# A gated cross-attention block on one core: early statistics by quads, four slots for normalized x1, another order on every engine

## The diff under test

The small statistics of pairs 2 to 7 are finished for two pairs at a time (one negated mean, one variance plus epsilon and one power for both), where each pair had its own; the aggregation is a function of its own. The normalized x1, its f16 high and low parts and their transposes have four slots instead of two. The last pair but one is stored whole from SyncE's queue, and the last pair's two column pieces are stored with all partitions, one from SyncE's queue and one from ScalarE's, where both queues stored half the partitions of everything. The loads are issued in another order, without the wait for the third x load, and the instructions of TensorE, ScalarE, VectorE and GpSimd stand in another order. Elsewhere in the diff, `u % 2` becomes `u % SLOTS`, and the waits on slots follow it.

```diff
--- before.py
+++ after.py
@@ -37,6 +37,7 @@
     CTX_PARTS = [(0, 1), (1, 4), (4, 8)]
     KEY_GROUPS = CTX_PARTS
     VALUE_GROUPS = [(0, 2), (2, 4), (4, 6), (6, 8)]
+    SLOTS = 4
...
@@ -139,8 +141,8 @@
         gates_loaded = sem("gates_loaded")
         signs_loaded = sem("signs_loaded")
         stored = sem("stored")
-        hi_landed = [sem(f"hi_landed{k}") for k in range(2)]
-        lo_landed = [sem(f"lo_landed{k}") for k in range(2)]
+        hi_landed = [sem(f"hi_landed{k}") for k in range(SLOTS)]
+        lo_landed = [sem(f"lo_landed{k}") for k in range(SLOTS)]
 
         zeros_set = sem("zeros_set")
...
+        def first_part(t):
+            return t if t < 2 else t // 2 + 1
+
+        def first_pairs(k):
+            return slice(k, k + 1) if k < 2 else slice(2 * k - 2, 2 * k)
+
...
@@ -206,13 +214,11 @@
             else:
                 engine.wait_ge(up_ready, t + 1 - sum(p < t for p in POOL_PAIRS))
 
-        def store_last(engine, p):
-
-            engine.wait_ge(out_ready, LAST)
-            engine.dma_start(out_results[halves[p], LAST - 1, :], x_all[halves[p], LAST - 1, :]).then_inc(stored, 16)
-            for k, (cols, _) in enumerate(last_halves):
-                engine.wait_ge(out_ready, LAST + 1 + k)
-                engine.dma_start(out_results[halves[p], LAST, cols], x_all[halves[p], LAST, cols]).then_inc(stored, 16)
+        def store_piece(engine, k):
+
+            cols = last_halves[k][0]
+            engine.wait_ge(out_ready, LAST + 1 + k)
+            engine.dma_start(out_results[:, LAST, cols], x_all[:, LAST, cols]).then_inc(stored, 16)
 
         @block.sync
         def _(sp):
...
@@ -237,14 +243,18 @@
 
             def turn_hi(u):
 
-                if u >= 2:
-                    sp.wait_ge(ffn_made, u - 1)
+                k = u % SLOTS
+                if u >= SLOTS:
+                    sp.wait_ge(ffn_made, u - SLOTS + 1)
                 sp.wait_ge(hi_ready, u + 1)
-                sp.dma_start_transpose(turned_hi[:, u % 2, :, :], flat_hi[:, u % 2, :]).then_inc(hi_landed[u % 2], 16)
+                sp.dma_start_transpose(turned_hi[:, k, :, :], flat_hi[:, k, :]).then_inc(hi_landed[k], 16)
 
             def turn_lo(u):
+                k = u % SLOTS
+                if u >= SLOTS:
+                    sp.wait_ge(ffn_made, u - SLOTS + 1)
                 sp.wait_ge(lo_ready, u + 1)
-                sp.dma_start_transpose(turned_lo[:, u % 2, :, :], flat_lo[:, u % 2, :]).then_inc(lo_landed[u % 2], 16)
+                sp.dma_start_transpose(turned_lo[:, k, :, :], flat_lo[:, k, :]).then_inc(lo_landed[k], 16)
 
...
@@ -257,32 +267,31 @@
 
 
             load_x(0)
+            load_x(1)
             sp.dma_start(wq_sb[:, :], Wq).then_inc(score_w_loaded, 16)
-            load_x(1)
             load_ctx(0)
+            load_x_quad(1)
             for k, scalar in enumerate((g_xattn, g_ffn, scale)):
                 sp.dma_start(gates[:, k:k + 1], scalar[None, :]).then_inc(gates_loaded, 16)
-            load_x_quad(1)
             load_ctx(1)
             load_ctx(2)
+            load_x_quad(2)
+            sp.dma_start(signs_raw[:, :, :], signs.rearrange("(k p) f -> p k f", p=P)).then_inc(signs_loaded, 16)
+            load_residual(0)
+            load_x_quad(3)
+            load_residual(2)
+            load_x_quad(5)
             load_residual(1)
-            load_x_quad(2)
-            load_x_quad(3)
-            sp.wait_ge(x_loaded[3], 32)
-            sp.dma_start(signs_raw[:, :, :], signs.rearrange("(k p) f -> p k f", p=P)).then_inc(signs_loaded, 16)
-            load_residual(2)
-            load_residual(0)
-            load_x_quad(5)
             load_x_quad(4)
             for v in range(QUADS - 2):
+                if v + 6 < QUADS:
+                    load_x_quad(v + 6)
+                if v + 3 < QUADS:
+                    load_residual(v + 3)
                 turn_hi(2 * v)
                 turn_hi(2 * v + 1)
                 turn_lo(2 * v)
                 turn_lo(2 * v + 1)
-                if v + 3 < QUADS:
-                    load_residual(v + 3)
-                if v + 6 < QUADS:
-                    load_x_quad(v + 6)
                 if v >= 1:
                     store(v - 1)
             turn_hi(LAST - 3)
@@ -291,8 +300,10 @@
             turn_lo(LAST - 2)
             store(QUADS - 3)
             store(QUADS - 2)
-            store_last(sp, 0)
-            sp.wait_ge(stored, 16 * (QUADS + 6))
+            sp.wait_ge(out_ready, LAST)
+            sp.dma_start(out_results[:, LAST - 1, :], x_all[:, LAST - 1, :]).then_inc(stored, 16)
+            store_piece(sp, 0)
+            sp.wait_ge(stored, 16 * (QUADS + 3))
 
         @block.tensor
...
@@ -458,9 +469,8 @@
             keep_warm(3)
             make_keys(0)
             turn_w()
+            scores(0)
             spread_gates()
-            keep_warm(2)
-            scores(0)
             scores(1)
             make_keys(1)
             make_values(0)
@@ -468,14 +478,15 @@
             make_keys(2)
             scores(2)
             make_values(2)
+            turn_probs(0, 0)
             scores(3)
+            keep_warm(2)
+            turn_probs(0, 1)
             make_values(3)
-            turn_probs(0, 0)
-            turn_probs(0, 1)
             turn_probs(1, 0)
             turn_probs(1, 1)
+            skip(0)
             scores(4)
-            skip(0)
             values(0)
             values(1)
             turn_probs(2, 0)
@@ -483,8 +494,8 @@
             turn_probs(2, 1)
             turn_probs(3, 0)
             skip(1)
+            turn_probs(3, 1)
             values(2)
-            turn_probs(3, 1)
             scores(6)
             turn_probs(4, 0)
             scores(7)
@@ -504,13 +515,13 @@
                 skip(v)
...
                 values(2 * v)
                 values(2 * v + 1)
+                ffn(2 * f, 0)
                 turn_probs(2 * q - 2, 0)
-                ffn(2 * f, 0)
+                turn_probs(2 * q - 2, 1)
                 ffn(2 * f + 1, 0)
-                turn_probs(2 * q - 2, 1)
-                turn_probs(2 * q - 1, 0)
                 ffn(2 * f, 1)
                 ffn(2 * f + 1, 1)
+                turn_probs(2 * q - 1, 0)
                 turn_probs(2 * q - 1, 1)
...
             skip(QUADS - 1)
+            values(LAST - 1)
+            values(LAST)
             ffn(LAST - 5, 1)
-            values(LAST - 1)
             ffn(LAST - 4, 0)
             ffn(LAST - 4, 1)
-            values(LAST)
             ffn(LAST - 3, 0)
             ffn(LAST - 3, 1)
             turn_x1(LAST - 1)
+            turn_x1(LAST)
             ffn(LAST - 2, 0)
             ffn(LAST - 2, 1)
-            turn_x1(LAST)
             ffn(LAST - 1, 0)
             ffn(LAST - 1, 1)
...
@@ -573,9 +584,10 @@
 
             def head(u):
                 act.wait_ge(x1_normed_ready, u + 1)
-                if u >= 2:
-                    act.wait_ge(hi_landed[u % 2], 16 * (u // 2))
-                nc.scalar.activation(flat_hi[:, u % 2, :], x1_normed[:, u % 2, :], ACT.Copy).then_inc(hi_ready, 1)
+                k = u % SLOTS
+                if u >= SLOTS:
+                    act.wait_ge(hi_landed[k], 16 * (u // SLOTS))
+                nc.scalar.activation(flat_hi[:, k, :], x1_normed[:, k, :], ACT.Copy).then_inc(hi_ready, 1)
...
@@ -624,41 +636,41 @@
             exponentials(2, 1)
             copy_probs(0, 0)
             copy_probs(0, 1)
+            exponentials(3, 0)
             copy_probs(1, 0)
             copy_probs(1, 1)
-            exponentials(3, 0)
             exponentials(3, 1)
             exponentials(4, 0)
             copy_probs(2, 0)
             exponentials(4, 1)
+            copy_probs(2, 1)
             copy_probs(3, 0)
             exponentials(5, 0)
-            copy_probs(2, 1)
             head(0)
             exponentials(5, 1)
             head(1)
             copy_probs(3, 1)
+            copy_probs(4, 0)
             exponentials(6, 0)
             exponentials(6, 1)
-            copy_probs(4, 0)
+            copy_probs(4, 1)
             exponentials(7, 0)
-            copy_probs(4, 1)
             exponentials(7, 1)
...
             for q in range(4, QUADS - 1):
                 exponentials(2 * q, 0)
                 exponentials(2 * q, 1)
+                exponentials(2 * q + 1, 0)
                 copy_probs(2 * q - 2, 0)
-                exponentials(2 * q + 1, 0)
                 copy_probs(2 * q - 2, 1)
                 exponentials(2 * q + 1, 1)
                 head(2 * q - 4)
                 copy_probs(2 * q - 1, 1)
+                head(2 * q - 3)
                 copy_probs(2 * q - 1, 0)
-                head(2 * q - 3)
...
+            copy_probs(LAST, 0)
             copy_probs(LAST, 1)
-            copy_probs(LAST, 0)
             head(LAST - 3)
             head(LAST - 2)
             late_head(LAST - 1)
             late_head(LAST)
-            store_last(act, 1)
...
-            def first_statistics(t):
```

(198 more changed lines are left out.)

2 lines of the change are left out of this document (1 added, 1 removed).

## What the kernel has to compute

```python
def _layernorm(x, axis=-1, eps=1e-05):
    m = jnp.mean(x, axis=axis, keepdims=True)
    v = jnp.var(x, axis=axis, keepdims=True)
    return (x - m) / jnp.sqrt(v + eps)

# x (32, 64, 512), ctx_1024 (32, 64, 128), Wq Wk Wv Wskip (64, 64), kernel (512, 512) of booleans
def _L0_xattn_ref(pcd_up, pcd_down, Wq, Wk, Wv, Wskip):
    q = jnp.einsum('oc,bcn->bon', Wq, pcd_up)
    k = jnp.einsum('oc,bcm->bom', Wk, pcd_down)
    v = jnp.einsum('oc,bcm->bom', Wv, pcd_down)
    scale = jnp.sqrt(jnp.asarray(q.shape[1], dtype=q.dtype))
    energy = jnp.einsum('bcn,bcm->bnm', q, k) / scale
    attention = jax.nn.softmax(energy, axis=-1)
    x = jnp.einsum('bnm,bcm->bcn', attention, v)
    skip = jnp.einsum('oc,bcn->bon', Wskip, pcd_up)
    return skip + x

def _L0_ffn_ref(x, kernel, scale):
    w = kernel.astype(x.dtype) * 2.0 - 1.0
    return scale * jnp.einsum('bsi,if->bsf', x, w)

x = x + jnp.tanh(g_xattn[0]) * _L0_xattn_ref(_layernorm(x), ctx_1024, Wq, Wk, Wv, Wskip)
x = x + jnp.tanh(g_ffn[0]) * _L0_ffn_ref(_layernorm(x), kernel, scale)
```

## The kernel as it stood

| | before |
|---|---|
| median of 3 runs | 108.4 us (107.84 to 108.49) |
| profiled execution | 108.12 us, span 106.3 us |
| TensorE matmul busy | 98.4 us, 93% of the span |
| VectorE busy | 85.4 us, 80% |
| GpSimd busy | 78.3 us, 74% |
| ScalarE busy | 75.1 us, 71% |
| granted TensorE clock | 0.994 |

### One profiled run, no edit

The page is one execution under the profiler, slowest core; times in us unless marked ns, Lnnn a source line. Parts: engine busy times, 40 slices in busy tenths (PEclk is TensorE's granted clock), DMA queues, the critical chain, the costliest instruction groups (busy, mean ns, idle before and its releaser), DMA issues.

```text
span 106.3 us, 2377 instructions
## 1 busy us (share of the span) xinstructions
PE 98.4 (93%) x740; PEld 58.5 (55%) x740; DVE 85.4 (80%) x205; ACT 75.1 (71%) x312; POOL 78.3 (74%) x91
## 2 busy tenths in 40 slices
PE   6999999899968999899999999999999999996970
PEld 6877759755427368346744682568165273333550
DVE  1486999998999899999998998959895291879660
ACT  0433999899989999799898999798998437202200
POOL 2220499998799999999998899789978998822000
PEclk9999999999999999999999999999999999999997
DMA  3799997999102449695996664498578744765355
GB/s 79 198 232 283 330 240 209 275 230 213 35 0 49 90 89 303 120 98 151 290 285 115 182 233 88 96 215 230 57 101 231 234 78 115 198 89 143 146 193 160
DMA packets 25219, 17.82 MB, mean 168 GB/s; under 512 B 16374, under 2 KB 19190, under 8 KB 25206
## 3 DMA queue, kind: packets, MB, share of 16 engines
q1 hardware_dynamic: 24598, 17.32, 67.6%
q10 hardware_dynamic: 608, 0.34, 1.1%
HBM read 9.80 MB, written 4.19 MB: 132 GB/s over the span
## 4 chain that ended last, share of the span: by engine, by line
PE 39%; DMA 17%; DVE 15%; POOL 12%; SPq 9%; issue 4%; POOLq 0%; DVEq 0%
PE ps_attn L412 8%; DMA up<-in_x 7%; DMA x_all<-in_x 7%; PE ps_scores L368 7%; PE ps_ffn L424 6%; PE ps_attn L424 5%; POOL flat_lo L967 4%; PE ps_attn L387 4%; POOL probs L949 4%; DMA turned_hi<-flat_hi 3%; PE ps_scores L424 3%; DVE x_moments L720 3%; PE ps_turned L404 3%; POOL x_normed L959 3%; DVE x L772 3%
## 5 line engine op out<-in xcount | busy, mean ns | idle before, releaser
L561 ACT ACTIVATE probs<-ps_scores,minus_max 128x128 f32<-128x128 f32 x128 | 45.3, 390 | 2.5 <-DVE minus_max L762 2.0
L949 POOL TENSOR_TENSOR probs<-probs,inv_sums 128x512 f32<-128x512 f32 x32 | 33.0, 1044 | 2.6 <-DVE inv_sums L767 2.6
L561 ACT ACTIVATION_READ_ACCUMULATOR probs<-ps_scores,minus_max 128x1 f32 x128 | 29.4, 230 | 0.0
L762 DVE TENSOR_REDUCE minus_max<-ps_scores 128x4 f32<-128x512 f32 x32 | 20.4, 672 | 0.2 <-PE ps_scores L368 0.2
L967 POOL TENSOR_TENSOR flat_lo<-x_normed,flat_hi 128x512 f16<-128x512 f32 x14 | 16.2, 1173 | 0.0
L412 PE MATMUL ps_attn<-probs_t,vals 128*64 128x512 f32 x64 | 15.9, 608 | 0.0
L368 PE MATMUL ps_scores<-keys,up 64*128 64x128 f32 x224 | 15.2, 281 | 0.6 <-DVE up L757 0.6
L772 DVE TENSOR_TENSOR x<-ps_attn,x_all 128x512 f32<-128x512 f32 x16 | 11.0, 687 | 5.2 <-PE ps_attn L412 4.8
L368 PEld LDWEIGHTS ps_scores<-keys,up 64*128 64x128 f32 x224 | 13.3, 187 | 3.0 <-DVE up L757 1.4
L716 DVE BATCH_NORM_STATS2 x_moments<-up 128x6 f32<-128x512 f32 x16 | 10.8, 683 | 3.5 <-DMA up<-in_x 3.5
L571 ACT ACTIVATE probs_t<-ps_turned 128x512 f32<-128x512 f32 x16 | 9.6, 601 | 4.4 <-PE ps_turned L404 4.3
(11 more groups left out here) (91 smaller groups left out, 143.0 us busy)
## 6 DMA issues: line engine op xcount, KB each, us to landing
up<-in_x SPq DMA_DIRECT2D x16, 256.0 KB, 5.7
x_all<-in_x SPq DMA_DIRECT2D x7, 512.0 KB, 4.4
out<-x_all SPq DMA_DIRECT2D x6, 512.0 KB, 4.0
ctx_in<-in_ctx SPq DMA_DIRECT2D x1, 512.0 KB, 6.0
x_all<-in_x SPq DMA_DIRECT2D x2, 256.0 KB, 6.4
out<-x_all SPq DMA_DIRECT2D x2, 256.0 KB, 5.2
ctx_in<-in_ctx SPq DMA_DIRECT2D x1, 384.0 KB, 4.9
signs_raw<-in_L_ffn_kernel SPq DMA_DIRECT2D x1, 256.0 KB, 3.7
```

The source lines that it names most:

```text
L561: last = nc.scalar.activation(probs[:, t % 4, b, j, :], ps_scores[t % 2][b][:, j, :], ACT.Exp, bias=minus_max[:, t, b, j:j + 1], accum_out ...
L762: nc.vector.tensor_reduce(minus_max[:, t, b, :], ps_scores[t % 2][b][:, :, :], AX_X, ALU.max, negate=True).then_inc(max_ready, 1)
L949: nc.gpsimd.tensor_tensor(probs[:, t % 4, b, :, :], probs[:, t % 4, b, :, :], inv_sums[:, t, b, :, None].broadcast_to([P, NT, M]), ALU.mul ...
```

## Expected

The prediction took TensorE to bound the steady stretch from 43.5 to 77 us, with gains only before and after it: 108.4 - 1.2 - 0.7 - 0.3 = 106.2 us. It predicted 106.3 us, range 104.6 to 108.3.

## Timing with the edit

Change in run time: -2.5%.

| | before | after |
|---|---|---|
| time | 108.4 us | 105.7 us by the ratio |
| ratio, with its 95% interval | 1 | 0.9746 (0.9705 to 0.9788) |
| span of the profiled execution | 106.3 us | 103.8 us |
| last skip product begins | 88.03 us | 87.67 us |
| from there to the end of the last matmul | 14.88 us | 13.45 us |

The changed kernel is 2.5% faster by this ratio. The ratios leave out executions that took over 1.5% longer than the fastest of their kernel, which are 15 of 20 of the changed kernel and 5 of 20 of the kernel before (over all of them the medians are 108.98 and 108.44 us), and profiles of such executions are compared behind their first 24 us unless it is said otherwise.

A forecast was written before the change was run, and what follows sets the result against it.

The forecast's parts named there:

- TensorE's steady rounds can't gain: From 43.5 to 77 us TensorE has no idle time, 10.2 us per round of two pairs; reordering the same matmuls gains nothing.
- The start brings 1.2 us: Ahead of the steady rounds, the earlier x load and fewer statistics instructions together save 1.2 us.
- 0.7 for the load of the second x quad moved ahead of the gates: In the start, VectorE waits 0.84 us for the second x load before the first maxima; issuing it earlier saves 0.7 us.
- 0.5 for fewer small statistics: In the start, one statistics set for two pairs spares full VectorE about six instructions and the steps between, 0.5 us.
- TensorE's 0.90 us wait near the end is the slot's; four slots and the earlier values give 0.7 us: Near the end, the last but two result's high part waits for a held slot; four slots and earlier values save 0.7 us.
- One store piece on each queue ends the issue 0.3 us earlier: At the last stores, one piece per queue instead of both ends ScalarE's queue's issue some 0.3 us before 104.43.
- The strongest case for slower: Steady rounds: ScalarE's copy waits behind the second result's head; TensorE loses 0.5 us in four rounds, about 109.6 us; slower 0.09.

The follow-up runs named there:

- the end alone: The kernel before with only four slots, TensorE's and VectorE's new order from the last values on, and the new last stores; ratio 0.9937 (0.9893 to 0.998).
- the start alone: The changed kernel with two slots, the old order from the last values on and the old last stores; ratio 1.0005 (0.9962 to 1.0048).

## Afterwards

### Why the prediction was right in its sum and wrong in its parts

The prediction was 106.3 us (its terms add up to 106.2); the ratio 0.9746 makes 105.7 us. The changed kernel timed again gave 0.9847 (0.977 to 0.9924), so the gain was 2.5% once and 1.5% once, and the predicted 1.9% lies between the two. The main cause is the end of the kernel. In the profiles 2.14 of the 2.5 us gained stand there: 0.71 in the last stores and 1.43 between the last skip product and the last matmul, 1.06 of them a wait of TensorE for a transposed part that is gone. With the whole end put back (last stores, order from the last values on, two slots) and all the rest of the change kept, the kernel took as long as before (ratio 1.0005, 0.9962 to 1.0048). The end is not enough either: these three parts alone, added to the kernel before, gave 0.9937 (0.9893 to 0.998).

- **"TensorE's steady rounds can't gain."** Right. A round of two pairs took 10.23 us before (skip product at 53.74 to 63.97) and 10.18 after (53.11 to 63.29).
- **"The start brings 1.2 us": 0.7 for the load of the second x quad moved ahead of the gates, 0.5 for fewer small statistics.** This step failed. The third quad's skip product began 0.73 us earlier and the last quad's 0.36 us earlier. The load did what was said at its own place: the first maxima came at 9.00 us instead of 9.71. That was lost on the way: the values of the first pair began at 23.38 instead of 23.30, and with all first loads back in their old order the ratio was 0.9861, beside 0.9847 for the changed kernel in the same comparison. Statistics by quads are worth 0.8 us between first and third skip product of the new order (22.41 us with statistics by pair, 21.63 without), but the kernel before took only 21.24 us there with its own order. Of the time won, little reached the end: with the start's parts alone TensorE began the steady rounds 0.93 us earlier and the last skip product 0.09 us earlier. In the first round it waited 0.64 us for a transposed part that took 4.9 us to land (2.8 in the kernel before), and the kernel was no faster.
- **"TensorE's 0.90 us wait near the end is the slot's; four slots and the earlier values give 0.7 us."** A gain there was right, its size and cause were not. The stretch from the last skip product to the last matmul went from 14.88 to 13.45 us, 1.43 us less: 1.06 for the wait and 0.36 for the regrouping, which the prediction left out. The wait was made by the landing. The transposing DMA (the transfer that turns a part) took 3.68 us to land in the kernel before. With the changed kernel's last order alone put back it was issued 4.80 us after the last skip product began, as in the changed kernel (4.81), took 4.09 us to land instead of 2.4 to 2.5, and the stretch took 14.83 us. In the kernel before the issue came 5.27 us after, so a slot can have cost 0.46 us at most; landed in 2.4 us it would have been there at 95.7 us, before TensorE was ready for it at 96.05 (an estimate from these rows). The new order does need four slots: with two it took 14.86 us, as the transposes wait for a product that stands behind the values.
- **"One store piece on each queue ends the issue 0.3 us earlier."** The term was undersized: 0.71 us in the profiles (2.87 to 2.16 us after VectorE's last piece), and 0.70 us again with the old stores alone put back (2.86 us). It counted one issue less on a queue, but each issue became shorter as well: 0.36 us instead of 0.70, and what follows the last issue by 0.1 us.

The terms in the profiles are 0.36 + 1.43 + 0.71 = 2.5 us, the whole difference of the spans; the prediction had 1.2 + 0.7 + 0.3 = 2.2. A start taken too high and an end taken too low cancelled, and that was luck.

The strongest case for slower, ScalarE's copies held up behind the head of the second result, didn't occur: TensorE had no wait at any values in the steady rounds. Its price was added up wrongly: four waits of 0.5 us, with the end's 0.7 and 0.3 us still gained, make 109.4 us and not 109.6.

What stays open is why the landing changed. The end alone gave only about the stores' 0.7 us because there too a transposing DMA took long to land, 4.19 us, and TensorE waited 1.01 us. One thing goes with all four long landings of the last stretch (3.7 to 4.2 us: the kernel before, the end alone, the start alone, the last order put back): one packet of an instruction queue (0.02 MB) moved 0.8 to 1.8 us after that DMA's issue. In the other seven profiles this packet came when the last of these DMAs had landed. No run moved the packet alone, so it isn't shown to be the cause. The stores' 0.7 us stands in every profile with the new stores. The other 1.4 us stands in the six profiled kernels that have the new order, four slots and the changed orders of the start (13.45 to 13.51 us), and not in the one that had the old start.

### What to carry to other kernels

Before you give a wait to the condition that the code shows, compare when the transfer was issued and how long it took to land: here a buffer was blamed for a landing of 3.7 us, and with four buffers and the old order the wait stayed, at 4.09 us. Don't add up parts that were timed alone: the end alone gave 0.6%, the start alone nothing, both together 1.5% to 2.5%. Time won ahead of a stretch bound by one engine counts only if it arrives there: of 0.93 us, 0.09 us did. After a reordering look at TensorE's clock in the first microseconds: a start at the lower clock put the steady rounds 3.0 us later here, more than the change gained. In the last microseconds, count each store's issue on its queue, and give every queue one whole piece rather than half of each.

### What the runs showed of the hardware

**Store issues.** The issue of a piece took 0.35 us where one queue stored all 128 partitions of it, and 0.52 to 0.70 us (1.40 for two) where two queues issued half of the partitions each at the same moment; the 64 KB halves landed 2.1 and 2.3 us after issue, the 128 KB whole in 1.7. The Trainium skill, "DMA: Bandwidth & Descriptors", in "Issuing engines are not separate DMA queues", says that transfers started by different engines run on the same 16 DMA engines, so that several issuers save only issue time. No row here tells which DMA engine moved a packet. As to the issue time, it was not saved by halving each piece over two queues: two pieces took 1.40 us to issue that way.

**A packet of instructions beside transposing DMAs.** The queues in the kernel before from 94 to 95 us (packets, MB, share of the 16 DMA engines), while the high part issued at 93.30 is on its way:

```profile
q1 hardware_dynamic: 374, 0.10, 47.7%
q8 instruction: 1, 0.02, 6.0%
q14 instruction: 1, 0.01, 2.0%
```

In the changed kernel from 93 to 97 us, until after the last of these DMAs has landed:

```profile
q1 hardware_dynamic: 1150, 0.27, 35.2%
```

Its q8 packet moved between 97 and 98 us. The landings were 3.7 us in the first case and 2.4 to 2.5 in the second.

**TensorE's clock after idle time in the start.** In the profiled execution of the changed kernel run again, TensorE stood idle 0.32 us for Wq and 1.29 us for the context; the stretches by windows (duration, then busy times, then granted clock, DMA share, GB/s) and its timeline:

```profile
4.00:8.00 4.00, 2.38 (x17) 1.39 (x17) 1.92 (x9) 0.05 (x1) 1.12 (x2) 0.94 0.97 241
8.00:12.00 4.00, 3.79 (x28) 3.39 (x30) 2.98 (x7) 1.14 (x5) 0.00 (x0) 0.50 1.13 269
12.00:16.00 4.00, 4.00 (x33) 2.67 (x30) 2.07 (x8) 3.14 (x17) 0.61 (x1) 0.71 1.11 210
16.00:20.00 4.00, 4.00 (x41) 2.86 (x39) 3.69 (x9) 3.89 (x23) 3.65 (x5) 1.00 1.06 235
```

```profile
7.12 0.79 PE L348 MATMUL ps_attn<-ctx_in,score_w 64*64 64x256 f32 x4 [1.29 <-DMA ctx_in<-in_ctx]
...
8.53 2.08 PE L379 MATMUL ps_scores<-first_keys,up 64*128 64x128 f32 x16 [0.21 <-DVE first_keys L700]
...
17.46 1.16 PE L379 MATMUL ps_scores<-keys,up 64*128 64x128 f32 x16
```

The granted clock was 0.50 from 8 to 12 us, the lower of the two levels, 1.2 GHz; 16 matmuls of one shape took 2.08 us then and 1.16 us at 2.4 GHz. The Trainium skill, "TensorE: Matmul & The Clock Gate", Part 1, says that the idle engine is throttled to 1.2 GHz and that activity releases it; these rows agree. The granted clock doesn't always show it: with two slots the same 16 matmuls took 2.08 us from 8.72 us on, and the clock stands at 1.00 from 8 to 12 us.

This start costs more than the change gains. The third quad's skip product began at 45.81 us in this execution and at 42.79 us in the first profile of the same kernel, 3.0 us later. It is there in six of nine profiled kernels with the changed orders of the start (the first 16 matmuls of the scores in 1.87 to 2.08 us), and in neither of the two with the old orders (32 in 2.06 us). The first loads don't make it, as with all of them put back it was there too (2.08 us). The change also moves two matmuls on zeros from ahead of the first scores to a later place, and no run put them back alone, so whether they would hold the clock up was not tried.
